# Expert weights by one DMA per tile instead of by copies on ScalarE and VectorE

## The diff under test

A table in DRAM, `w_tab`, gets one row of 1158 floats for each expert and partition: W1 (512), W2 (512), b1 (4), the scale and shift of the normalisation (2), and b2 (128). SP's queue builds it by DMAs during units 10 to 12 of the scan stage; GpSimd makes the columns of b1, scale and shift at the start. The loads of all weights into SBUF are gone, as are the copies on ScalarE and VectorE. Instead ScalarE reads the tile's expert number and issues one DMA of 593 KB into one of six buffers, four tiles ahead, once the output of the tile that used the buffer is made. Every user of the weights waits for that DMA.

```diff
+W_B1, W_LN, W_B2 = 2 * HID, 2 * HID + HB, 2 * HID + HB + 2
+WT = W_B2 + C
+WR = 6
+    w_tab = nc.dram_tensor("w_tab", (NE, P, WT), F32).ap()
+        w_at = [(pads if i < 3 else held)[:, WT * (i % 3):WT * (i % 3) + WT] for i in range(WR)]
...
-                if n == UNITS - 2:
-                    sp.wait_ge(emptied, FILL["x", UNITS - 1, 1])
-                    sp.dma_start(w1_sb, W1.rearrange("e c h -> c e h")).then_inc(s_w1, 16)
-
+                if n == 10:
+                    sp.dma_start(w_tab[:, :, 0:HID], W1).then_inc(s_table, 16)
+                if n == 11:
+                    for hb in range(HB):
+                        sp.dma_start(w_tab[:, :, HID + C * hb:HID + C * hb + C], W2[:, P * hb:P * hb + P, :]).then_inc(s_table, 16)
+                if n == 12:
+                    sp.dma_start(w_tab[:, :, W_B2:WT], b2.unsqueeze(1).to_broadcast([NE, P, C])).then_inc(s_table, 16)
+                    sp.wait_ge(shift_made, 3)
+                    sp.dma_start(w_tab[:, :, W_B1:W_B2].rearrange("e p k -> p e k"), expert_cols[:, :, :]).then_inc(s_table, 16)
...
-            sp.dma_start(b2_rep, b2.rearrange("(a e) c -> a (e c)", a=1).to_broadcast([P, NE * C]).rearrange(
-                "p (e c) -> p e c", c=C)).then_inc(s_b2, 16)
-            sp.wait_ge(sum_done, STEPS - 4)
-            sp.dma_start(w2_sb, W2.rearrange("e (b p) c -> p (e b) c", p=P)).then_inc(s_w2, 16)
...
+            def load_weights(k):
+
+                if k % GT == 0:
+                    act.wait_ge(tiles_known, 2 * (k // GT + 1))
+                expert = act.value_load(tab_i[0:1, 0, k:k + 1], min_val=0, max_val=NE - 1)
+                wait(act, y_ready, k - WR + 1)
+                act.dma_start(w_at[k % WR], w_tab[bass.ds(expert, 1), :, :].rearrange("a p c -> (a p) c")
+                              ).then_inc(s_w_at[k % WR], 16)
+
+            act.wait_ge(s_table, 16 * (1 + HB + 2))
+            act.wait_ge(fill, FILL["x", UNITS - 1, 1])
+            act.wait_ge(sum_done, STEPS)
+            for k in range(WR - 2):
+                load_weights(k)
...
-            def first_weights(k):
-
-                if k % GT == 0:
-                    act.wait_ge(tiles_known, 2 * (k // GT + 1))
-                expert = act.value_load(tab_i[0:1, 0, k:k + 1], min_val=0, max_val=NE - 1)
-                wait(act, o_ps, k - 2)
-                act.activation(w1_at[:, k % 3, :], w1_sb[:, expert, :], ACT.Copy).then_inc(w1_ready, 1)
-
-            act.wait_ge(s_w1, 16)
-            first_weights(0)
-            first_weights(1)
             for k in range(TILES):
                 act.wait_ge(h_ps, k + 1)
-                act.wait_ge(w_ready, 2 * (k + 1))
+                act.wait_ge(s_w_at[k % WR], 16 * (k // WR + 1))
                 wait(act, o_ps, k - 1)
                 for hb in range(HB):
                     act.activation(gel[:, k % 2, hb, :], bank[k % 2][:, P * hb:P * hb + P], ACT.Gelu,
-                                   bias=b1_at[:, k % 3, hb:hb + 1]).then_inc(h_act, 1)
-                if k + 2 < TILES:
-                    first_weights(k + 2)
+                                   bias=w_at[k % WR][:, W_B1 + hb:W_B1 + hb + 1]).then_inc(h_act, 1)
+                if k + WR - 2 < TILES:
+                    load_weights(k + WR - 2)
...
-            def weights(k):
-
-                expert[k] = dve.value_load(tab_i[0:1, 0, k:k + 1], min_val=0, max_val=NE - 1)
-                wait(dve, o_ps, k - 2)
-                dve.tensor_copy(w2_at[:, k % 3, :], w2_sb[:, expert[k], :]).then_inc(w_ready, 1)
-                dve.tensor_copy(b1_at[:, k % 3, :], vec[:, ROW_B1:ROW_B1 + NE * HB].rearrange("p (e h) -> p e h", e=NE)
-                                [:, expert[k], :]).then_inc(w_ready, 1)
...
                 dve.wait_ge(x_turned, k + 1)
+                dve.wait_ge(s_w_at[k % WR], 16 * (k // WR + 1))
+                wait(dve, h_ps, k - 2)
+                dve.tensor_scalar(xt_at[:, k % 3, :], bank[2 + k % 2][:, 0:P], w_at[k % WR][:, W_LN:W_LN + 1],
+                                  w_at[k % WR][:, W_LN + 1:W_LN + 2], ALU.mult, ALU.add).then_inc(x_ready, 1)
...
             def expand(k):
                 pe.wait_ge(x_ready, k + 1)
-                pe.wait_ge(w_ready, 2 * (k + 1))
-                pe.wait_ge(w1_ready, k + 1)
+                pe.wait_ge(s_w_at[k % WR], 16 * (k // WR + 1))
```

More of the change, by code:

```diff
@@ L167, in build @@
         tab_i = sb("tab_i", [P, 2, TILES], I32)
+        expert_cols = sb("expert_cols", [P, NE, HB + 2])
         idx_i = sb("idx_i", [P, 2 * YR], I32)
@@ L210, in build @@
         x_turned, x_ready, w_ready, dest_read = sem("x_turned"), sem("x_ready"), sem("w_ready"), sem("dest_read")
-        w1_ready = sem("w1_ready")
+        s_table, shift_made, s_w_at = sem("s_table"), sem("shift_made"), [sem(f"s_w_at{i}") for i in range(WR)]
         y_ready, final = sem("y_ready"), sem("final")
@@ L241, in build @@
         hT, qT, xnT = c_rep[:, 0, :], c_rep[:, 1, :], tT
[L242 to L245, removed]
+        pads = xpad[:, :, :].rearrange("p m c -> p (m c)")
+        held = ring[:, 2:4, :].rearrange("p a c -> p (a c)")
+        w_at = [(pads if i < 3 else held)[:, WT * (i % 3):WT * (i % 3) + WT] for i in range(WR)]
         xt_at = ring[:, 0, 3 * HID:3 * HID + 3 * P].rearrange("p (k c) -> p k c", c=P)
-        b1_at = ring[:, 0, 3 * HID + 3 * P:3 * HID + 3 * P + 3 * HB].rearrange("p (k c) -> p k c", c=HB)
         y_at = ring[:, 4, 2 * HID:2 * HID + YR * C].rearrange("p (k c) -> p k c", c=C)
@@ L251, in build @@
         y_back = flat_c[:, 0:2 * T].rearrange("p (q r n c) -> p q r n c", q=NQ, r=2, c=C)
-        b2_rep = dt[:, 0, :, :].rearrange("p a c -> p (a c)").rearrange("p (e c) -> p e c", c=C)
         small, at = zs[:, 0, :, :].rearrange("p a c -> p (a c)"), 0
@@ L368, in _ @@
                                  pad_row[:, :].unsqueeze(1).to_broadcast([P, some // P, WROW])).then_inc(s_pads, 16)
-                if n == UNITS - 2:
-                    sp.wait_ge(emptied, FILL["x", UNITS - 1, 1])
-                    sp.dma_start(w1_sb, W1.rearrange("e c h -> c e h")).then_inc(s_w1, 16)
+                if n == 10:
[7 more added lines that the diff above has]
+                    sp.dma_start(w_tab[:, :, W_B1:W_B2].rearrange("e p k -> p e k"), expert_cols[:, :, :]).then_inc(s_table, 16)
             sp.wait_ge(bu_dve, dve_made(STEPS - 4))
             sp.dma_start(t_tok, x.rearrange("b h w c -> (b h w) c").rearrange("(n p) c -> p n c", p=P)).then_inc(s_again, 16)
-            sp.wait_ge(exp_done, 4 * 8 * (UNITS - 1))
-            sp.dma_start(b2_rep, b2.rearrange("(a e) c -> a (e c)", a=1).to_broadcast([P, NE * C]).rearrange(
-                "p (e c) -> p e c", c=C)).then_inc(s_b2, 16)
-            sp.wait_ge(sum_done, STEPS - 4)
-            sp.dma_start(w2_sb, W2.rearrange("e (b p) c -> p (e b) c", p=P)).then_inc(s_w2, 16)
             def results_back(q, tiles):
@@ L458, in _ @@
                                        ALU.mult, ALU.mult).then_inc(skip_made, 1)
+            pool.tensor_copy(expert_cols[:, :, 0:HB], vec[:, ROW_B1:ROW_B1 + NE * HB].rearrange(
+                "p (e k) -> p e k", e=NE)).then_inc(shift_made, 1)
+            pool.tensor_copy(expert_cols[:, :, HB], vec[:, ROW_LNG:ROW_LNG + NE]).then_inc(shift_made, 1)
+            pool.tensor_copy(expert_cols[:, :, HB + 1], vec[:, ROW_LNB:ROW_LNB + NE]).then_inc(shift_made, 1)
             def prep(n):
@@ L1021, in tile_table @@
                 dve.wait_ge(tiles_known, 2 * (g + 1))
-            expert = {}
-            def weights(k):
-                expert[k] = dve.value_load(tab_i[0:1, 0, k:k + 1], min_val=0, max_val=NE - 1)
-                wait(dve, o_ps, k - 2)
-                dve.tensor_copy(w2_at[:, k % 3, :], w2_sb[:, expert[k], :]).then_inc(w_ready, 1)
-                dve.tensor_copy(b1_at[:, k % 3, :], vec[:, ROW_B1:ROW_B1 + NE * HB].rearrange("p (e h) -> p e h", e=NE)
-                                [:, expert[k], :]).then_inc(w_ready, 1)
             add_x(0, bank[7])
@@ L1093, in _ @@
             tile_table(0, bank[7][:, EN:EN + NE])
[L1094 to L1097, removed]
             choose(1, bank[3][:, 0:EN])
@@ L1104, in slots_in @@
                 dve.wait_ge(x_turned, k + 1)
-                scale, shift = vec[:, ROW_LNG:ROW_LNG + NE], vec[:, ROW_LNB:ROW_LNB + NE]
-                dve.tensor_scalar(xt_at[:, k % 3, :], bank[2 + k % 2][:, 0:P], scale[:, bass.ds(expert[k], 1)],
-                                  shift[:, bass.ds(expert[k], 1)], ALU.mult, ALU.add).then_inc(x_ready, 1)
+                dve.wait_ge(s_w_at[k % WR], 16 * (k // WR + 1))
+                wait(dve, h_ps, k - 2)
+                dve.tensor_scalar(xt_at[:, k % 3, :], bank[2 + k % 2][:, 0:P], w_at[k % WR][:, W_LN:W_LN + 1],
+                                  w_at[k % WR][:, W_LN + 1:W_LN + 2], ALU.mult, ALU.add).then_inc(x_ready, 1)
                 at = k % (2 * YR)
@@ L1116, in slots_out @@
                     dve.wait_ge(s_y[k % YR], 16 * (k // YR))
```

(11 more changed lines are left out.)

## The program it belongs to

```python
logits = xt @ Wr + br                              # 2048 tokens, 8 experts
top_p, top_idx = jax.lax.top_k(softmax(logits), 2)
weights = top_p / top_p.sum(axis=-1, keepdims=True)
xe = xn[None, :, :] * ln_g[:, None, :] + ln_b[:, None, :]
h = gelu(einsum('end,edh->enh', xe, W1) + b1)      # W1: 8 x 128 x 512
y = einsum('enh,ehd->end', h, W2) + b2             # W2: 8 x 512 x 128
out = (weights[:, :, None] * y_of_chosen_experts).sum(axis=1)
```

## Baseline

| what | value |
|---|---|
| median of 3 runs | 1043.34 us (1040.04 to 1045.26) |
| profiled execution | 1043.23 us, span 1041.5 us |
| busy share of the span | PE 84%, PEld 40%, DVE 88%, ACT 61%, POOL 84% |
| DMA | 164.83 MB, mean 158 GB/s |
| chain that ended last, by engine | DVE 36%, POOL 21%, issue 19%, PE 16%, ACT 6%, DMA 1% |

### Its profile

How to read it: one execution, slowest core, us unless ns; L and a number is a source line. 1 busy time by engine, 2 the same in 40 slices (tenths; PEclk the granted TensorE clock), 3 DMA queues, 4 the chain that set the end, 5 groups by cost and what they waited for, 6 DMA issues and landing times.

```text
span 1041.5 us, 9517 instructions
## 1 busy us (share of the span) xinstructions
PE 875.9 (84%) x2560; PEld 417.7 (40%) x2560; DVE 917.1 (88%) x862; ACT 632.3 (61%) x1055; POOL 879.3 (84%) x333
## 2 busy tenths in 40 slices
PE   5748888988898889888988898889988778669993
PEld 3313333433343334333433343334333333469982
DVE  6179999999999999999999999999999999755573
ACT  1455757675667566756675758475847444558872
POOL 3059999999999999999999999999999995367542
PEclk8879998999899999999999999999999898659997
DMA  3345356565657474756565353535355622023322
GB/s 90 141 185 196 132 199 171 202 169 203 173 198 178 193 204 188 189 191 180 202 169 204 135 208 134 206 130 202 124 206 199 234 75 74 22 61 86 112 82 82
DMA packets 60313, 164.83 MB, mean 158 GB/s; under 512 B 6772, under 2 KB 38788, under 8 KB 43876
## 3 DMA queue, kind: packets, MB, share of 16 engines
q1 hardware_dynamic: 57108, 159.02, 46.1%
q0 software_dynamic: 2496, 5.13, 1.4%
q10 hardware_dynamic: 656, 0.07, 0.0%
HBM read 147.46 MB, written 16.74 MB: 158 GB/s over the span
## 4 chain that ended last, share of the span: by engine, by line
DVE 36%; POOL 21%; issue 19%; PE 16%; ACT 6%; DMA 1%; DVEq 1%; POOLq 0%; SPq 0%; ACTq 0%
DVE ring L877 24%; POOL ring L487 12%; DVE ring L862 8%; PE da_ps L1397 3%; POOL dt L464 3%; POOL ring L478 3%; PE y_ps L1405 3%; POOL u L467 3%; PE y_ps L1257 2%; PE work L1207 2%; ACT da_ps L658 1%; DVE b_rep L1126 1%; ACT L605 1%; ACT L609 1%; ACT xi L605 1%
## 5 line engine op out<-in xcount | busy, mean ns | idle before, releaser
L487 POOL TENSOR_TENSOR ring<-ring,c_rep 128x2048 f32<-128x2048 f32 x127 | 572.4, 4531 | 27.4 <-DVE ring L877 27.2
L877 DVE TENSOR_TENSOR_SCAN ring<-da_ps,ring 128x1024 f32<-128x1024 f32 x256 | 570.9, 2272 | 5.3 <-ACT da_ps L658 5.3
L1257 PE MATMUL y_ps<-ring,ident 128*128 128x512 f32 x1024 | 485.6, 621 | 69.9 <-POOL ring L487 69.9
L658 ACT ACTIVATE da_ps<-dt,decay 128x512 f32<-128x512 f32 x512 | 330.1, 681 | 164.7 <-DVE ring L877 164.0
L1257 PEld LDWEIGHTS y_ps<-ring,ident 128*128 128x128 f32 x1024 | 197.3, 198 | 347.9 <-issue 233.8
L862 DVE TENSOR_TENSOR ring<-u_ps,b_rep 128x2048 f32<-128x2048 f32 x96 | 217.9, 2270 | 28.1 <-ACT u_ps L635 14.7
L1207 PE MATMUL work<-xpad,w_conv 128*128 128x512 f32 x256 | 128.3, 647 | 22.4 <-ACT xi L595 20.8
L478 POOL TENSOR_TENSOR ring<-u,b_rep 128x2048 f32<-128x2048 f32 x32 | 145.3, 4540 | 0.0
L1207 PEld LDWEIGHTS work<-xpad,w_conv 128*128 128x128 f32 x256 | 51.1, 205 | 95.8 <-issue 64.0
L551 POOL DMA_INDIRECT y_rows<-ring,idx_i x46 | 44.7, 973 | 37.3 <-DVE ring L1117 32.8
L785 ACT ACTIVATE ring<-da_ps,ring 128x128 f32<-128x128 f32 x184 | 52.6, 368 | 20.6 <-PE da_ps L1397 20.6
(11 more groups left out here) (220 smaller groups left out, 664.7 us busy)
## 6 DMA issues: line engine op xcount, KB each, us to landing
b_rep<-bc_rows SPq DMA_DIRECT2D x64, 1024.0 KB, 4.7
c_rep<-bc_rows SPq DMA_DIRECT2D x64, 1024.0 KB, 4.8
slot_rows<-pad_row SPq DMA_DIRECT2D x8, 1161.0 KB, 13.1
ring<-slot_rows SPq DMA_DIRECT2D x46, 64.5 KB
xpad<-in_L_ffn_W_dram SPq DMA_DIRECT2D x1, 2048.0 KB, 11.5
c_rep<-y_rows SPq DMA_DIRECT2D x8, 256.0 KB, 3.5
bc_rows<-xdbl SPq DMA_DIRECT2D x16, 64.0 KB, 3.0
out_dram<-b_rep SPq DMA_DIRECT2D x4, 256.0 KB
```

The lines of the kernel that those rows point to most:

```text
L487: pool.tensor_tensor(ring[:, step % RING, :], ring[:, step % RING, :], c_rep[:, g, :], ALU.mult).then_inc(cmul_done, 1)
L658: act.activation(da_ps[:, CH * (2 * p + i):CH * (2 * p + i) + CH], dt[:, n % 2, d, :], ACT.Exp, scale=decay[:, place(n)[0], d, s:s + 1]).t ...
L877: dve.tensor_tensor_scan(h, a, h, 0.0, ALU.mult, ALU.add).then_inc(scan_done, 1)
L1257: ins = pe.matmul(y_ps[d][:, :], ident[:, :], ring[:, step % RING, CH * i:CH * i + CH], start=False, stop=(SG * g + i == S - 1))
```

## Timing with the edit

The kernel now needs 1.6% more time.

The changed kernel takes 1061.3 us (median of 4 runs, 1059.68 to 1062.25) against 1043.86 us (1040.04 to 1045.26): a ratio of 1.0164, 95% interval 1.0148 to 1.0181. It is slower by 17.4 us.

The account below looks back on a forecast made before the run. The prediction took nearly full DMA engines to bound the expert stage, at 1.9 to 2.2 us a tile: 42 tiles at 2.2 instead of 2.07 us add 5.5 us, giving 1049 us, range 1035 to 1066.

Parts of the forecast that it names:

- TensorE sets the pace before, so the copies are mostly off the path and worth at most some 5 us: Expert stage: removing ScalarE's 643 ns and VectorE's 431 ns copies a tile gains about 5 us at most.
- A load needs 1.4 to 1.7 us of all DMA engines, and with the tile's other traffic that makes 1.9 to 2.2 us a tile: Expert stage: a 593 KB load at 426 or 356 GB/s plus 0.53 us for the tile's rows, at or above TensorE's pace.
- 42 tiles at 2.2 instead of 2.07 us cost 5.5 us, and that is the sum: Expert stage: four of 46 tiles are loaded ahead; the other 42 slow to 2.2 us, costing 5.5 us, so 1049 us.
- The stage starts when it started: Before the expert stage: no later start was counted; building the table in the scan stage should hide there.
- 1061 us: Expert stage: the time if long and small packets hinder each other, at 2.5 us a tile; no separate chance given.

## Looking back

### Why the forecast had the direction right and the size wrong

The main cause of the slower kernel is the traffic of the weights. The 46 loads of 593 KB fill the DMA engines in the expert stage (share 0.99 at 347 GB/s over 60 us, against 0.34 at 97 GB/s before). With 262 KB a load (W1 alone) and everything else unchanged, the kernel took 1039.74 us; with the full traffic added to the kernel before, and nothing using it, it took 1058.57 us. So the bytes make the loss, and not the waits, the lead, or the issue on ScalarE. The largest single part, about half, falls in one place: SP reads the first group's results back in mid-stage, the tiles' next rows stand behind these reads in SP's queue, and with the DMA engines full the results took 15.6 us to land instead of 5.8. TensorE stood 7.2 us there.

The forecast of 1049 us, 5.7 us slower, missed by size: the loss was 17.4 us. Step by step:

- *TensorE sets the pace before, so the copies are mostly off the path and worth at most some 5 us.* This came close. With the copies gone and only 262 KB loaded a tile, the stage took 89.4 us instead of 95.4, a gain of 6.0. With the DMA engines full, that gain is not seen: traffic beside the old copies gave a stage of 108.4 us, traffic without the copies 109.5.
- *A load needs 1.4 to 1.7 us of all DMA engines, and with the tile's other traffic that makes 1.9 to 2.2 us a tile.* This held: at the 347 GB/s measured a load needs 1.71 us, the upper end, and the 60 us ahead of the large stall show 2.13 us a tile, against 1.98 before.
- *42 tiles at 2.2 instead of 2.07 us cost 5.5 us, and that is the sum.* This is the step that failed. It counted the pace of undisturbed tiles alone, and took for granted that whatever else moves in the stage still finds room. In mid-stage SP reads 1 MB of the first group's results back. With the DMA engines full they got 67 GB/s of the some 350 that were moved, 15.6 us in all, and the next tile's rows landed 0.2 us behind the last of them. The rows asked for before covered 8.6 us of this; then TensorE stood, and worked 2.92 us of 10. With a quarter of these results read the kernel took 1051.76 us and the stage 99.0 us: 3.6 us over the stage before, near the 5.5 that were forecast, against 14.1 for the full change. The term left out is thus worth some 7 to 10 us (7 by the ratios to the kernel before, 9.5 by the medians, 10.5 by the stage of one execution each), though the bytes left out need only 2.3 us. They cost more than that because the rows wait for the slowest of the reads: within the stage TensorE stood 12.0 us for rows in the changed kernel, 6.9 with a quarter read, and none before. After the stall it also restarts at half the clock (granted 0.50), eight matmuls in 1.71 instead of 0.89 us; how the rest divides was not measured.
- *The stage starts when it started.* Not stated, but the sum implied it. The first product with W1 began 4.7 us later. Of this, 2.4 us lie ahead of any load of weights, where the first tokens are scattered into the slots; the kernel with the traffic and no table was as late there, so the table is not needed for them. Kernels that are alike up to there differ by 3.1 us at this place, so much of it may be the spread of executions. The other 2.3 us lie between the first scatter into the slots and the first product (29.4 us against 27.0). In that stretch the last scatter took 4.29 us to land in the changed kernel and 2.29 us with loads of 262 KB; this fits the four loads ahead that share the engines, but the kernel with the traffic alone took 26.9 us there, so what makes it stays open.

The forecast also named 1061 us, as what 2.5 us a tile would give if long and small packets hindered each other. The number is met, but by luck: the undisturbed tiles took 2.13 us, and about half of the loss is the stall. Whether the length of the packets has a part in how little of the rate the results got was not tested.

The parts add up: 4.7 us of later start and 14.1 us of longer stage, less 0.1 us behind it, give the 18.7 us between the two profiled spans.

The Trainium skill's page "DMA: Bandwidth & Descriptors", section "Issuing engines are not separate DMA queues", states that DMAs issued by different engines run on the same 16 DMA engines and interleave. The trace agrees: the weights go through ScalarE's queue, and yet the results that GpSimd scatters land in a median of 5.1 us from issue instead of 2.4, and SP's reads of results in 9.1 instead of 3.7. Another issuing engine bought no room of its own.

### What to carry to other kernels

Before a copy on an engine is replaced by a DMA, add up the bytes of everything that moves in that stage, and ask what the burst in its middle (results read back, stores) will find. At a DMA share of 0.99 there was no slack for it here: a burst worth 2.3 us of transfer cost 7 to 10 us. Look also at which queue holds the burst: here the inputs that stood behind it in the same queue landed after it, even where they were asked for earlier. TensorE did without them for 8.6 us, which was enough while the results took 5.8 us, and not when they took 15.6. A copy of 0.43 or 0.64 us on an engine with idle time was cheaper than 593 KB through DMA engines that needed 1.71 us for it.

### What was unexpected of the hardware

Asking for rows up to eight tiles ahead instead of four made their landing slower at the stall (12.42 us instead of 8.55) and returned only 3.3 us. In each of the five kernels with added loads, the rows asked for after the results landed 0.2 us behind the last of these, whether they had been asked for 5.1 us before (262 KB a load) or 12.4 us.

Building the table showed that the issue of a DMA can itself hold a queue: each of the four DMAs that put W2 into the table kept SP 0.8 to 4.0 us, against 0.34 us for ScalarE's issue of a tile's load. No loss of time from it was found. At the stall the issue of one 256 KB read kept SP 3.52 us, where the four reads together took 2.28 us before.
